# A two-layer gated attention and mixture-of-experts kernel: low parts of the expert weights behind the norm, router weights turned behind the third expert's first matmuls

## What was changed

On GpSimd, the first low part of w1 leaves its place ahead of the root of lny; all four now run behind it, and behind a new wait for VectorE's two norms of lny (lny_sb), which also stands ahead of the sum r2. On TensorE, the turn of the router weights moves from behind the second layer of expert 0 to behind the first layer of expert 2. On ScalarE, the copy wT moves from ahead of the relus of expert 2 to behind them.

```diff
--- before.py
+++ after.py
@@ -528,13 +528,14 @@
             hidden(0)
             hidden(1)
             expert_out(0)
-            pe.wait_ge(s["weights_sb"], 1)
-            for qt in range(2):
-                last = pe.transpose(MX[0:2 * E, qt * 128:qt * 128 + 128], wc[:, qt].bitcast(F32), ident)
-            last.then_inc(s["wT_ps"], 1)
             for e in range(1, E):
                 if e + 1 < E:
                     hidden(e + 1)
+                if e == 1:
+                    pe.wait_ge(s["weights_sb"], 1)
+                    for qt in range(2):
+                        last = pe.transpose(MX[0:2 * E, qt * 128:qt * 128 + 128], wc[:, qt].bitcast(F32), ident)
+                    last.then_inc(s["wT_ps"], 1)
                 if e <= E // 2:
 
                     if e == 1:
@@ -661,9 +662,10 @@
             act.activation(egap[:], gap[:], ACT.Exp).then_inc(s["egap_sb"], 1)
             relu(0)
             relu(1)
-            copy(wT[:], MX[0:2 * E, 0:S], "wT_ps", 1, "wT_sb")
             for e in range(2, E):
                 relu(e)
+                if e == 2:
+                    copy(wT[:], MX[0:2 * E, 0:S], "wT_ps", 1, "wT_sb")
                 if e - 2 < E // 2:
                     copy(wbc[:, 2 * e - 4:2 * e - 2].rearrange("p e q -> p (e q)"), PV[:], "wbc_ps", e - 1, "wbc_sb")
 
@@ -1014,11 +1016,11 @@
             for qt in range(2):
                 scaled_powers(qt * NB, "xd_sb")
             with_bias(r1, x1, gfb, 5, "r1_sb")
-            low_part(w1l, w1raw, w1h, 0, "w1h_sb", "w1l_sb")
             root("lny")
             pool.wait_ge(s["x2_sb"], 2)
+            pool.wait_ge(s["lny_sb"], 2)
             with_bias(r2, x2, gbo[1], 5, "r2_sb")
-            for h in (1, 2, 3):
+            for h in range(4):
                 low_part(w1l, w1raw, w1h, h, "w1h_sb", "w1l_sb")
             for h in range(4):
                 if h >= 2:
```

## What the kernel has to compute

```python
x = x + tanh(g_xattn[0]) * L0_xattn(layernorm(x), ctx)    # 16 heads of 8, segments and causal mask
x = x + tanh(g_ffn[0])   * L0_ffn(layernorm(x))           # both sides quantised in blocks of 32, one 128x128 matmul
x = x + tanh(g_xattn[1]) * L1_xattn(layernorm(x), ctx)    # 16 heads, bias and padding mask on the keys
x = x + tanh(g_ffn[1])   * L1_ffn(layernorm(x))

def L1_ffn(tgt):                                          # E = 8 experts, F = 512
    logits = einsum('bsd,ed->bse', tgt, Wr) + br
    top_v, top_i = top_k(logits, 2)
    router_w = sum(one_hot(top_i, 8) * softmax(top_v)[..., None], -2)
    h = relu(einsum('bsd,efd->bsef', tgt, W1) + b1)
    o = einsum('bsef,edf->bsed', h, W2) + b2
    return layer_norm(tgt + einsum('bsed,bse->bsd', o, router_w), gamma, beta)
```

## Where the time went without the edit

| | us |
|---|---|
| device time, median of 3 (lowest, highest) | 135.62 (135.44, 137.14) |
| the profiled execution, span of the slowest core (2) | 138.1 |
| its other cores | 129.6 to 134.1 |
| TensorE busy (share) | 119.8 (87%) |
| VectorE | 74.7 (54%) |
| ScalarE | 61.0 (44%) |
| GpSimd | 49.0 (35%) |
| GpSimd, w1l, 4 pieces at L949 | 9.4, mean 2.373 each |
| GpSimd, w2l, 4 pieces at L949 | 9.3, mean 2.354 each |
| the rounding at L810 on core 0, three times: least, median, most | 0.215, 0.217, 2.429 |
| the norm at L692 on core 0, lnf, twice: least, most | 0.344, 0.348 |
| the norm at L692 on core 0, lny, twice: least, most | 0.736, 2.375 |
| first start of wsel's matmul for the router weights (L547), core 2 | 111.95 |

### Its profile

One profiled execution on the slowest core, in us unless ns is written; L12 is line 12 of the kernel. 1 busy time (PEld: TensorE's weight loads), 2 busy tenths in 40 slices (PEclk: granted clock), 3 DMA queues, 4 the chain that ended last, 5 costly groups with the idle time before them and its releaser, 6 DMA issues.

```text
span 138.1 us, 1995 instructions; the slowest of 8 cores (129.6 to 138.1 us)
## 1 busy us (share of the span) xinstructions
PE 119.8 (87%) x698; PEld 86.9 (63%) x698; DVE 74.7 (54%) x214; ACT 61.0 (44%) x119; POOL 49.0 (35%) x73
## 2 busy tenths in 40 slices
PE   6799999999999889949297799898869599999870
PEld 6764745666575456939174674533759499999850
DVE  2203432367661257986629773511548648876862
ACT  4233122338837226733153463753117387775500
POOL 5507300006831102904999960000044804222221
PEclk9999999999999999986868555556999999999997
DMA  4699999300000000000000000000000000000001
GB/s 70 188 250 280 280 365 318 138 0 2 5 0 0 5 0 2 0 0 2 0 0 0 0 0 5 0 0 0 5 0 0 2 0 5 0 0 0 0 0 38
DMA packets 2645, 6.77 MB, mean 49 GB/s; under 512 B 695, under 2 KB 1976, under 8 KB 2380
## 3 DMA queue, kind: packets, MB, share of 16 engines
q1 hardware_dynamic: 2636, 6.65, 16.3%
HBM read 6.52 MB, written 0.13 MB: 48 GB/s over the span
## 4 chain that ended last, share of the span: by engine, by line
PE 43%; issue 22%; POOL 19%; DVE 7%; DMA 3%; ACT 2%; SPq 1%; POOLq 1%; DVEq 0%; ACTq 0%
POOL w1l L949 7%; PE QB L299 6%; POOL w2l L949 5%; PE KS L265 3%; DMA cin<-in_ctx 3%; POOL rsel L1037 3%; PE QB L442 2%; PE KS L326 2%; PE PV L339 2%; PE QB L302 2%; PE KS L422 2%; PE KS L419 2%; PE KS L425 2%; PE MX L339 2%; PE QB L444 2%
## 5 line engine op out<-in xcount | busy, mean ns | idle before, releaser
L299 PE MATMUL QB<-stacks_sb 32*128 32x128 f32 (+1 forms) x64 | 21.7, 469 | 1.9 <-DVE mxp L723 1.5
L299 PEld LDWEIGHTS QB<-stacks_sb 32*128 32x128 f32 x64 | 14.0, 288 | 8.7 <-issue 3.5
L621 ACT ACTIVATE P<-KS,late 128x256 f32<-128x256 f32 x32 | 12.6, 478 | 5.4 <-PE KS L425 5.4
L591 ACT ACTIVATE P<-KS,ebc 128x512 f32<-128x512 f32 x16 | 10.0, 684 | 7.1 <-PE KS L326 7.0
L723 DVE TENSOR_REDUCE mxp<-QB 128x2 fp32r<-128x512 f32 x16 | 10.5, 689 | 4.0 <-PE QB L299 4.0
L326 PE MATMUL KS<-stacks_sb 32*128 32x256 f32 (+2 forms) x64 | 11.9, 453 | 0.0
L859 DVE TENSOR_TENSOR stacks_sb<-P,stacks_sb 128x512 fp32r<-128x512 f32 x16 | 11.1, 693 | 0.6
L247 PE MATMUL KS<-zeros 128*128 128x256 f32 x53 | 10.1, 347 | 1.2 <-DVE zeros L872 1.2
L720 DVE TENSOR_REDUCE mxp<-QB 128x1 fp32r<-128x128 f32 x16 | 4.7, 292 | 11.4 <-PE QB L302 10.7
L980 POOL TENSOR_SCALAR_AFFINE_SELECT P<-P 64x128 f32<-64x128 f32 x8 | 2.3, 289 | 22.2 <-ACT P L587 22.2
L442 PE MATMUL QB<-stacks_sb,w2h 128*128 128x256 f32 x32 | 9.7, 305 | 0.4 <-DVE stacks_sb L859 0.4
(11 more groups left out here) (216 smaller groups left out, 262.0 us busy)
## 6 DMA issues: line engine op xcount, KB each, us to landing
w1raw<-in_w SPq DMA_DIRECT2D x1, 2048.0 KB, 13.2
w2raw<-in_w SPq DMA_DIRECT2D x1, 2048.0 KB, 18.8
late<-in_late SPq DMA_DIRECT2D x1, 472.0 KB, 6.3
wkv<-in_kv SPq DMA_DIRECT2D x1, 320.0 KB, 5.7
wqo<-in_qo SPq DMA_DIRECT2D x1, 320.0 KB, 6.0
wkv<-in_kv SPq DMA_DIRECT2D x1, 192.0 KB, 4.5
wqo<-in_qo SPq DMA_DIRECT2D x1, 192.0 KB, 4.2
xin<-in_x SPq DMA_DIRECT2D x1, 128.0 KB, 2.1
```

Of the source, the lines that this page charges most:

```text
L299: last = pe.matmul(dst[:, at:at + nk], qs[l][r, t, qt * 128:qt * 128 + 128], ks[l][r, t, 0:nk], start=True, stop=not causal, skip_group_ch ...
L621: act.activation(hr[:, e % 2, f], KS[:, 2 * (e % 2) + f // 2, (f % 2) * S:(f % 2) * S + S], ACT.Relu, bias=c("b1")[:, k:k + 1]).then_inc(s ...
```

## Timing with the edit

The edit saved 2.5% of the run time.

The changed kernel took 132.37 us (median of 5, 131.19 to 132.64) against 135.62 us for the kernel before (median of 5): ratio 0.975, 95% interval 0.970 to 0.979. It is faster, by 3.25 us.

What follows compares the result with a forecast made beforehand. The prediction took slowest core 2 as setting the time, with two waits involving GpSimd before attention of layer 1 and one ahead of the second expert. Gains 1.35 + 2.2 + 0.1 = 3.65 us off 135.62 gave 132.0 us, range 130.8 to 134.0.

Steps and rivals of the forecast that it cites:

- a first collision of GpSimd and VectorE: GpSimd's 2.46 us subtraction beside VectorE's two roundings ahead of the turn of xd; removing it was to gain 1.35 us.
- a second: VectorE's two norms of lny, 3.05 us beside GpSimd, 0.7 at most undisturbed; gain 2.2 us, 2.3 at best.
- 0.1 in the expert stage: Third expert's first matmuls fill TensorE's 1.67 us wait for weights; wsel's matmul comes 0.25 us earlier at most; 0.1 summed.
- Attention was said to stay unchanged: Attention of layer 1, behind the turns of lny, was expected to take the same time; no gain in the sum.
- 1.4 us of cost on cores where the weights are ready when TensorE comes: Expert stage, cores idling only 0.2 us for weights: the change would cost 1.4 us, but they ended 4 us earlier.
- The way to slower that the prediction priced: Only the norm's 2.2 us return, expert-stage clock 0.81 costs 2.2, late copy 1.4: 137.0 us; slower by over 2%: 0.03.

## Afterwards

### Why the prediction was right, and where its steps were wrong

The prediction, 132.0 us in a range of 130.8 to 134.0 with 0.70 on faster by over 2%, held: 132.37 us, 2.5% faster. That it came so near is in part luck. It added up 1.35 us for a first collision of GpSimd and VectorE, 2.2 for a second and 0.1 in the expert stage, 3.65 in all. By the means over the cores, the stretch with the first grew by 0.5 us, that with the second shrank by 2.5, attention, which the sum left out, by 2.2, and the stage from lnz to the end grew by 0.9: 3.3 us. The slowest core, which sets the time, gained 3.25.

**The main cause of the gain** is that GpSimd no longer works beside VectorE's two norms of lny. The norms took 3.05 us before on core 2 and take 0.60 now, and on all eight cores the stretch from the turn of the quantised activations xd to the second turn of lny fell, from 6.9 to 4.4 us. With the GpSimd part of the change alone the median of all core spans was 129.3 us, against 133.45 for the kernel before beside it. With the first low part of w1 put back in its old place, but the wait for the norms kept, the stretch stayed at 4.4 us and attention at 31.4, so it is the wait that does it. The prediction had 2.2 us for this; it measured 2.5. That VectorE is locked out for as long as the GpSimd instruction runs was read rightly: a norm that takes 0.34 us alone took 2.37, one GpSimd subtraction's length. The Trainium skill ("SBUF — State Buffer", section "SBUF: two separate sides") says that these two engines share a port pair which one instruction holds to its end, on VectorE's side an operation in a two-port fast mode or with two inputs in SBUF. The traces agree: the tensor_scalar that rounds went from 0.22 to 2.43 us, and a tensor_tensor with both inputs in SBUF (L806, 0.28 us at its least) took 0.83 beside GpSimd's short sums and products.

**Attention was said to stay unchanged; that step failed.** It fell from 33.6 to 31.4 us, nearly as much as the norms gave. Before, TensorE idled 1.9 us between the two turns of lny while the second norm was locked out, and core 2's granted clock in the 4 us behind it was 0.57, near the lower of its two levels, 1.2 GHz of 2.4; the four query matmuls took 2.04 us. After, there is no idle time between the turns, the clock there is 1.00 and those matmuls take 1.10. From the second turn to lnz the clock stood at 0.50 for 22.6 to 26.9 us before and for 17.1 to 20.5 after. With the 16 warming matmuls ahead of lny taken out of the changed kernel, TensorE idled 2.6 us there, the clock was 0.50 behind it (core 3) and attention took 33.3 us again, with GpSimd's low parts still behind the norms. So the wait cost twice, once itself and once as clock. The Trainium skill ("TensorE: Matmul & The Clock Gate", section "What's actually happening") says that low clock is the default and that activity releases it; the runs agree, 0.57 and 0.50 behind idle time, 1.00 without it.

**The first collision was sized by the wrong core.** The prediction gave 1.35 us for GpSimd's first subtraction leaving the two roundings of the quantiser, from core 2, where the warming matmuls ran at full clock. On such cores it was worth a little more, 7.9 us down to 6.4 from the first norm of lnf to the turn of xd. But on cores that come to this place at half clock, the keys' matmuls in front end so late that xd is ready before the 32 warming matmuls even start, and these take another 4.1 to 5.4 us. The turn waits for them: xd was ready at 52.32 on core 7 and turned at 57.68. Six of the eight cores were like that after the change, the three slowest among them, against four before, and on three of them the 32 took over 5 us, before on none (4.1 to 4.2); so the mean of this stretch grew. With the first low part put back where it collides, the stretch took 9.6 to 10.9 us on such cores, no more than the 9.5 to 11.0 without the collision. With 8 warming matmuls instead of 32 it fell to 6.6 to 7.6 us on every core. The trace of before held this already: four of its other cores took 9.5 to 9.8 us there, with xd ready 1.7 to 2.0 us ahead of its turn.

**The experts' part: the idle time moved, as said, but its price was missed.** Here the turn of the router weights on TensorE and their copy on ScalarE go later. The prediction had the wait for the router weights only move, with 0.1 us gained. Where TensorE had waited 1.67 us for them, it now waits 0.24 and then 1.0 for the copy wT behind the third expert's relus, and from the norm in front of the experts (lnz) to wsel's first matmul, which spreads the router weights, it takes 10.5 us instead of 10.8. The prediction also named 1.4 us of cost on cores where the weights are ready when TensorE comes. That was right: on the one such core after the change the wait for the copy is 1.41 us and the stretch 11.5 us, where such cores took 10.1 to 10.5 before, five of the eight. It was set aside because those cores ended 4 us or more ahead of core 2. But core 2 was behind only because it came 6 to 9 us late to the first norm of lnf, and from there to the end it took 85.5 us, less than core 6, where the weights were ready, with 87.6.

What the sum left out is the clock. In half of the cores it fell to 0.50 within 2 us behind that wait, single matmuls went from 0.28 to 0.41 us for about 3.4 us (core 1), and the rest took 27.6 us instead of 26.1. With this part alone the kernel was slower (median core span 136.0 us against 133.45, of which 1.5 us lie behind lnz; seven cores of eight at 27.6); with the GpSimd part alone no core fell. With the copy put ahead of the relus again, the wait was 0.55 us, no core fell, and the kernel took 129.97 us against 135.8 beside it. So 1.5 us of loss per core that falls is in the measured 132.37, and the outcome is a gain from GpSimd's part less a smaller loss from the experts' part: from lnz to the end 37.5 us, against 36.8 with the GpSimd part alone. The way to slower that the prediction priced, a clock of 0.81 in the expert stage, shows on no core of the profile after. That the clock falls on some cores and not on others with the same wait stays open.

### What to carry to other kernels

Look for a VectorE instruction that lasts as long as the GpSimd instruction beside it, and hold the long GpSimd work behind the short VectorE one; it cost nothing here, as the low parts still ended some 11 us ahead of GpSimd's next work, the root of lnz (81.4 and 92.1 on core 7). Read a wait of TensorE twice, for itself and for the clock behind it, and look at several cores: fixed warming matmuls cover a wait on a full-clock core and are the wait on a half-clock one. When work is moved to fill an idle stretch, check which copy on another engine it now queues behind.

### What the runs showed of the hardware that was not expected

A granted clock of 1.00 in a view was not always the clock. In the profile before, core 2 shows 1.00 from 8 to 20 us, and yet its pairs of 128x256 matmuls took 1.22 us, where core 0 took 0.70:

```profile
10.05 1.22 PE L265 MATMUL QB<-xnT,wqo 128*128 128x256 f32 x2
...
13.37 1.22 PE L265 MATMUL QB<-xnT,wqo 128*128 128x256 f32 x2
```

```profile
9.43 0.70 PE L265 MATMUL QB<-xnT,wqo 128*128 128x256 f32 x2
...
12.87 0.70 PE L265 MATMUL PV<-xnT,wqo 128*128 128x256 f32 x2
```

1.22 is also what a pair took on core 7 of the changed kernel, where the record has 0.50. The trace's record of the clock of core 2 before begins only at 47.6 us; the 1.00 ahead of it stands where nothing was recorded. Of the 64 cores in the eight profiles of this case seven are like that: their record begins at 47.3 to 61.9 us instead of 4.1 to 7.5, a first such pair took 1.22 us where all the others took 0.70, and they came to the first norm of lnf at 52.5 to 53.7 us, the others at 42.8 to 47.0. They occurred with the kernel before and with others made from the two, so the change has no part in them. That their clock was low from the start is argued from these durations; nothing else shows it. Neither the 1.00 that the table of before has for core 2 up to 47 us nor its place as the slowest core says anything of this kernel.
